# Buffers of its own for the first groups and the last tiles, weight pieces four slots apart, and other slots for the routing's counting matmuls

**Profile.** How to read it: one execution, slowest core, us unless ns; L and a number is a source line. 1 busy time by engine, 2 the same in 40 slices (tenths; PEclk the granted TensorE clock), 3 DMA queues, 4 the chain that set the end, 5 groups by cost and what they waited for, 6 DMA issues and landing times. The chain is left out here.

```text
span 2730.5 us, 86870 instructions
## 1 busy us (share of the span) xinstructions
PE 2599.8 (95%) x38404; PEld 1759.9 (64%) x38469; DVE 2011.8 (74%) x3013; ACT 1713.0 (63%) x2259; POOL 690.2 (25%) x492
## 2 busy tenths in 40 slices
PE   4899999998899999999999999999999999999995
PEld 3566666665566666666666666666666666666664
DVE  6899989999988853433433334348999999999995
ACT  6777767765676655544554555447777767677663
POOL 3111121111777710000000000003253444444313
PEclk8999999999999999999999999999999999999997
DMA  3356566322555432332323322111353343334322
GB/s 105 96 133 140 139 141 146 89 60 82 168 153 145 135 78 72 95 95 71 102 82 83 103 65 66 51 45 37 82 89 89 85 88 88 74 72 90 63 47 38
DMA packets 405417, 251.34 MB, mean 92 GB/s; under 512 B 291432, under 2 KB 369200, under 8 KB 404784
## 3 DMA queue, kind: packets, MB, share of 16 engines
q1 hardware_dynamic: 383536, 203.82, 29.3%
q0 software_dynamic: 21504, 41.96, 7.2%
HBM read 65.32 MB, written 121.63 MB: 68 GB/s over the span
## 5 line engine op out<-in xcount | busy, mean ns | idle before, releaser
L1214 DVE TENSOR_TENSOR arena<-arena 128x1024 bf16<-128x1024 f32 (+1 forms) x1032 | 1217.3, 1210 | 116.1 <-ACT arena L863 114.1
L863 ACT ACTIVATE arena<-pair 128x1024 f32<-128x1024 f32 (+1 forms) x1032 | 1011.3, 1017 | 410.0 <-PE pair L643 407.0
L643 PE MATMUL pair<-qT,kT 64*128 64x512 f16 x6144 | 771.6, 379 | 36.0 <-ACT arena L863 29.2
L662 PEld LDWEIGHTS bank<-vhl,arena 128*128 128x128 bf16 x8192 | 543.6, 99 | 183.5 <-issue 176.3
L662 PE MATMUL bank<-vhl,arena 128*128 128x65 bf16 x8192 | 648.6, 193 | 0.2 <-issue 0.2
L664 PE MATMUL bank<-vhl,arena 128*128 128x64 bf16 x8192 | 645.9, 195 | 0.0
L664 PEld LDWEIGHTS bank<-vhl,arena 128*128 128x128 bf16 x8192 | 547.1, 97 | 7.3
L1263 POOL TENSOR_TENSOR q_small<-q_small,minus_half 128x8 f32<-128x8 f32 x64 | 150.3, 2348 | 1317.2 <-DVE q_small L1121 1316.8
L643 PEld LDWEIGHTS pair<-qT,kT 64*128 64x128 f16 x6144 | 255.1, 94 | 328.4 <-ACT arena L863 66.3
L870 ACT ACTIVATE h_f<-pair,b1T 128x512 f32<-128x512 f32 x320 | 218.9, 684 | 377.7 <-PE pair L687 377.2
L701 PE MATMUL bank<-w_hl,arena 128*128 128x256 bf16 x3840 | 426.9, 273 | 0.4
(11 more groups left out here) (191 smaller groups left out, 1745.3 us busy)
## 6 DMA issues: line engine op xcount, KB each, us to landing
routed_rows<-h_f SPq DMA_DIRECT2D x80, 256.0 KB, 2.9
expert_rows<-att SPq DMA_DIRECT2D x40, 512.0 KB, 2.8
raw<-in_L_ffn_w SPq DMA_DIRECT2D x32, 512.0 KB, 4.3
q_rows<-qhl SPq DMA_DIRECT2D x60, 256.0 KB
o_rows<-o_hl SPq DMA_DIRECT2D x56, 256.0 KB, 2.3
xn_rows<-s_hl SPq DMA_DIRECT2D x16, 512.0 KB, 3.3
out<-in_L_attn_x SPq DMA_DIRECT2D x16, 512.0 KB, 4.2
out<-w_lo POOLq DMA_DIRECT2D x64, 128.0 KB
```

The lines of the kernel that those rows point to most:

```text
L643: t = nc.tensor.matmul(into, kT[g // BG % 2][rows, k_part, keys], qT[g % 2][rows, h // 2 * 2 + q_part, :], start=(k_part + q_part == 0), s ...
L662: nc.tensor.matmul(bank[:, at:at + DH + 1], p_top[:, s, cols, 1], V[:, kb, 0:DH + 1], start=(kb == 0 and qb == 0), stop=False, skip_group_ ...
L863: nc.scalar.activation(p_f32[:, n % NP, columns(n)], pairs[n % 2][:, columns(n)], ACT.Exp).then_inc(exped, 1)
L1214: nc.vector.tensor_tensor(p_lo[:, n % NP, c], p_f32[:, n % NP, c], p_top[:, n % NP, c, 1], ALU.subtract).then_inc(lowed, 1)
```

**Timings so far.**

| what | value |
|---|---|
| median time of 3 runs | 2737.29 us (2734.51 to 2742.35) |
| time of the profiled execution | 2732.32 us, its span 2730.5 us |
| PE busy (matmul) | 2599.8 us, 95% |
| DVE busy | 2011.8 us, 74% |
| ACT busy | 1713.0 us, 63% |
| POOL busy | 690.2 us, 25% |
| PE busy in 0 to 50 and 50 to 100 us | 20.02 and 39.66 us |
| PE busy in 600 to 650, 650 to 700, 700 to 750 us | 42.57, 42.35 and 42.78 us |
| DVE busy in the same three | 46.69, 49.45 and 43.71 us |
| PE busy in 2650 to 2700 us and in the rest to 2730.5 us | 43.51 and 8.38 us |
| ACT instructions of one early group and its q tile, by the timeline | 2.07 + 1.06 + 1.92 + 1.15 + 0.69 + 0.69 + 0.65 us, and two copies of 1.0 us |

**Computes.**

```python
xn = layernorm(x)                                   # x: (4, 2048, 256) f32
# s: attention on layernorm(xn) * norm_g; 8 heads of 64, one k and v for all heads
q = l2norm(xn2 @ Wq) * 4;  k = l2norm(xn2 @ Wkv[:, :64]) * 4;  v = xn2 @ Wkv[:, 64:]
s = layernorm(softmax(q k^T) v @ Wout) * out_norm_g
# g: 8 experts, top 2 of them by xn @ wr.T, at most 2560 tokens each (dispatch by a running count)
y_e = gelu(xn[rows of e] @ w1[e] + b1[e]) @ w2[e] + b2[e]      # w1: 256x1024, w2: 1024x256
g = silu(sum over a token's kept experts of gate * y_e)
out = x + s * g
```

**Change tried.** The first four groups take their own k/v buffers and the first four tiles their own q buffers, laid over space that is not yet in use, and the waits on the sibling before go. Their slots move. The last four tiles take their own buffers for the rest of the split and the transposed output; their splits stand one slot apart, and their combinations begin before the post slots. `combine` has four gather and work buffers in place of two. Pieces of experts' weights stand four slots apart in place of three, with casts two slots later; the output weights' piece moves to slot 30; the counting matmuls, the scatters and the first weights move by 2 to 6 slots.

```diff
-    S_AT = [3 * g for g in range(BG)] + [...]
+    S_AT = [4 * g for g in range(BG)] + [...]
-    KV_AT = [12 + 6 * g for g in range(BG)]
+    KV_AT = [12 + 4 * g for g in range(BG)]
-    Q_AT = [12 + 6 * j for j in range(GT)]
+    Q_AT = [12 + 4 * j for j in range(GT)]
...
-            at = experts_at + 4 * j if g == XG else place["post", 0, 0] + 1 + 6 * j
-            O_SPLIT.append(at + 1)
+            at = experts_at + 4 * j if g == XG else place["post", 0, 0] + 3 * j
+            O_SPLIT.append(at + 1 if g == XG else place["post", 0, 0] + 1 + j)
             O_TURN.append(at + 4)
-            O_PROJECT.append(at + 7)
+            O_PROJECT.append(at + (7 if g == XG else 8))
...
-    C_AT = [base[XG + 1] + 20 + 13 * t if t < EARLY else O_SPLIT[t] + 8 if t // GT in BY_PE else
-            base[t // GT + 1] + 34 + 12 * (t % GT) for t in range(NT)]
+    C_AT = [base[XG + 1] + 20 + 13 * t if t < EARLY else place["post", 0, 0] - 4 + 4 * (t % GT) if t // GT == NG - 1
+            else base[t // GT + 1] + 34 + (9 if t // GT == NG - 2 else 12) * (t % GT) for t in range(NT)]
...
-    SCATTER_AT = [R_AT + 45 + s + s // 3 for s in range(TOP_K * NT)]
+    SCATTER_AT = [R_AT + 49 + s + s // 3 for s in range(TOP_K * NT)]
-    W_AT = [R_AT + 46, R_AT + 62] + [...]
+    W_AT = [R_AT + 50, R_AT + 66] + [...]
...
+        def o_rest_of(t):
+            return cut(flat(s_hl[0], BF16), t % GT, [INNER]) if t // GT == NG - 1 else o_hl[0][:, 1, :]
+        def oT_of(t):
+            last = cut(flat((s_hl[1], xT_out)[t % GT // 2], BF16), t % 2, [2 * IC, P])
+            return last if t // GT == NG - 1 else cut(flat(o_hl[1], BF16), 0, [2 * IC, P])
...
-        y_got = [cut(flat(w1_lo[0], F32), i, [TOP_K, D]) for i in range(2)]
+        y_got = [cut(flat(buf, F32), i, [TOP_K, D]) for buf in (w1_lo[0], w1_hi[0]) for i in range(2)]
+        c_work = [cut(flat(buf, F32), i, [2 * D]) for buf in (w1_hi[1], w2_hl[0]) for i in range(2)]
...
+        first_kv = [flat(w2_hl[g // 2], F32)[:, g % 2 * 1024:(g % 2 + 1) * 1024] for g in range(BG)]
+        first_q = [arena[:, 6144 * (j + 1):6144 * (j + 2)].bitcast(F32) for j in range(GT)]
+        # kv_of, kn_of, khl_of, qf_of, qn_of, qhl_of: these for the first four, the old buffers after
...
-        PIECE_AT = [3, 3, 7] + [W_AT[e] + 3 * k for e in range(E) for k in range(4)]
+        PIECE_AT = [3, 3, 30] + [W_AT[e] + 4 * k for e in range(E) for k in range(4)]
...
             def route():    # TensorE
-                    yield from clock.at(R_AT + 20 + 3 * k)
+                    yield from clock.at(R_AT + 22 + 7 * k)
...
             def weights(p):    # ScalarE; VectorE the same with 4 for 2
-                yield from clock.at(PIECE_AT[p] + 1)
+                yield from clock.at(PIECE_AT[p] + (3 if p >= 3 else 1))
...
             def prepare_kv(g):    # ScalarE
-                act.wait_ge(k_scaled, g)
-                act.wait_ge(v_split, g)
+                if g >= BG:
+                    act.wait_ge(k_scaled, g)
+                    act.wait_ge(v_split, g)
...
             def project_out(t_id):    # VectorE; ScalarE the like
-                    dve.wait_ge(o_turned, by_pe(t_id))
-                    for i in range(2):
-                        dve.wait_ge(o_stored[i], 16 * (u // 2))
-                    rest = o_rest
+                    if g == XG:
+                        dve.wait_ge(o_turned, by_pe(t_id))
+                        for i in range(2):
+                            dve.wait_ge(o_stored[i], 16 * (u // 2))
+                    rest = o_rest_of(t_id)
```

More of the change, by code:

```diff
@@ L163, in build_program @@
     base = [place["scores", first_step(g)] for g in range(NG)]
-    S_AT = [3 * g for g in range(BG)] + [base[0] + 24 * (g - BG) - 1 for g in range(BG, NG)]
+    S_AT = [4 * g for g in range(BG)] + [base[0] + 24 * (g - BG) - 1 for g in range(BG, NG)]
     S_SHIFT, S_NORM, S_HI, S_LO, S_STORE, S_TURN, S_LOGITS = [
         [early] * BG + [late] * (NG - BG) for early, late in ((3, 5), (4, 7), (5, 9), (6, 11), (9, 12), (9, 15), (12, 28))]
-    KV_AT = [12 + 6 * g for g in range(BG)]
+    KV_AT = [12 + 4 * g for g in range(BG)]
     KV_AT += [base[g - BG] + 22 for g in range(BG, NG)]
     EARLY_K_TURN, EARLY_Q_TURN = 9, 11
-    Q_AT = [12 + 6 * j for j in range(GT)]
+    Q_AT = [12 + 4 * j for j in range(GT)]
     for t in range(GT, NT):
@@ L197, in build_program @@
     R_AT = S_AT[-1] + S_LOGITS[-1] + 2
-    SCATTER_AT = [R_AT + 45 + s + s // 3 for s in range(TOP_K * NT)]
+    SCATTER_AT = [R_AT + 49 + s + s // 3 for s in range(TOP_K * NT)]
     assert all((at - base[0]) % 4 != 1 for at in SCATTER_AT)
-    W_AT = [R_AT + 46, R_AT + 62] + [place["hidden", NQ * (e - 1), 0] + 14 for e in range(2, E)]
+    W_AT = [R_AT + 50, R_AT + 66] + [place["hidden", NQ * (e - 1), 0] + 14 for e in range(2, E)]
     def by_pe(t_id):
@@ L279, in build_program @@
         moving = [cut(flat(buf, F16), i, [2 * D]) for buf in (xT_out, s_hl[0]) for i in range(4)]
-        c_work = [sb(f"c_work{i}", [P, 2 * D], F32) for i in range(2)]
         kv_f = sb("kv_f", [P, GT, W], F32)
@@ L289, in build_program @@
         qhl = sb("qhl", [P, H // 2, 2, 2, DH], F16)
-        q_his, q_los = qhl[:, :, 0, :, :], qhl[:, :, 1, :, :]
         xT = sb("xT", [P, 2 * DC, S], F16)
@@ L298, in build_program @@
         o_hl = [sb(f"o_hl{i}", [P, 2, INNER], BF16) for i in range(2)]
-        o_rest, oT = o_hl[0][:, 1, :], cut(flat(o_hl[1], BF16), 0, [2 * IC, P])
+        def o_rest_of(t):
[3 more added lines that the diff above has]
+            return last if t // GT == NG - 1 else cut(flat(o_hl[1], BF16), 0, [2 * IC, P])
         o_small = sb("o_small", [P, 16], F32)
@@ L330, in build_program, with kv_of, kn_of, khl_of @@
         wr_sb, b1_sb = start_f32[0:E, 0:D], start_f32[0:E * FC, D:D + P]
+        first_kv = [flat(w2_hl[g // 2], F32)[:, g % 2 * 1024:(g % 2 + 1) * 1024] for g in range(BG)]
+        first_q = [arena[:, 6144 * (j + 1):6144 * (j + 2)].bitcast(F32) for j in range(GT)]
+        def kv_of(g):
+            return first_kv[g][:, 0:GT * W].rearrange("p (j n) -> p j n", j=GT) if g < BG else kv_f[:, :, :]
+        def kn_of(g):
+            return cut(flat(w1_hi[0], F32), g, [GT, DH]) if g < BG else k_n[:, :, :]
+        def khl_of(g):
+            return first_kv[g][:, GT * W:2 * GT * W].bitcast(F16).rearrange(
+                "p (j k a b) -> p j k a b", j=GT, k=2, a=2) if g < BG else khl[:, :, :, :, :]
+        def qf_of(t):
+            return first_q[t][:, 0:INNER].rearrange("p (h n) -> p h n", h=H) if t < GT else q_f[:, :, :]
+        def qn_of(t):
+            return first_q[t][:, INNER:2 * INNER].rearrange("p (h n) -> p h n", h=H) if t < GT else q_n[:, :, :]
+        def qhl_of(t):
+            return first_q[t][:, 2 * INNER:3 * INNER].bitcast(F16).rearrange(
+                "p (a k b n) -> p a k b n", a=H // 2, k=2, b=2) if t < GT else qhl[:, :, :, :, :]
         att_top = [flat(a, BF16).rearrange("p (j c t) -> p j c t", j=GT, t=2) for a in att]
@@ L398, in build_program @@
         c_loaded = [sem(f"c_loaded{i}") for i in range(2)]
-        y_gathered = [sem(f"y_gathered{i}") for i in range(2)]
+        y_gathered = [sem(f"y_gathered{i}") for i in range(4)]
         x_copied = sem("x_copied")
@@ L552, in prepare_kv @@
                             t = nc.tensor.transpose(view[:, (k * GT + j) * P:(k * GT + j + 1) * P],
-                                                    khl[:, j, k, :, :].rearrange("p a b -> p (a b)"), ident16[:, :])
+                                                    khl_of(g)[:, j, k, :, :].rearrange("p a b -> p (a b)"), ident16[:, :])
                     t.then_inc(k_turned_early, 1)
@@ L582, in prepare_q @@
                         t = nc.tensor.transpose(view[:, h * P:(h + 1) * P],
-                                                qhl[:, h // 2, h % 2, :, :].rearrange("p a b -> p (a b)"),
+                                                qhl_of(t_id)[:, h // 2, h % 2, :, :].rearrange("p a b -> p (a b)"),
                                                 ident16[:, :])
@@ L590, in project_out @@
                 if g in BY_PE:
-                    turned = oT
+                    turned = oT_of(t_id)
                     yield from clock.at(O_TURN[t_id])
@@ L602, in project_out @@
                             cols = slice(c * P, (c + 1) * P)
-                            part = o_rest[:, cols] if k else att_top[g % 2][:, j, cols, 1]
+                            part = o_rest_of(t_id)[:, cols] if k else att_top[g % 2][:, j, cols, 1]
                             t = nc.tensor.transpose(view[:, (k * IC + c) * P:(k * IC + c + 1) * P], part,
@@ L787, in prepare_kv @@
                 act.wait_ge(kv_projected, g + 1)
-                act.wait_ge(k_scaled, g)
-                act.wait_ge(v_split, g)
+                if g >= BG:
+                    act.wait_ge(k_scaled, g)
+                    act.wait_ge(v_split, g)
                 act.wait_ge(s_rstd, g + 1)
                 for j in range(GT):
```

(58 more changed lines are left out.)

**After the run.** Change in run time: -1.1%.

The kernel after takes 2707.93 us (median of 4 runs, 2705.72 to 2711.56) against 2738.56 us for the kernel before, timed beside it (4 runs, 2734.51 to 2742.35). The ratio is 0.9893 with a 95% interval of 0.9875 to 0.9911, so 24 to 34 us less.

A forecast was written before the change was run, and what follows sets the result against it. TensorE's matmuls, busy for 2599.8 of 2730.5 us, were taken to bound the kernel. Gains of 10 + 8 + 5 = 23 us off 2737.3 gave 2714 us, with 2699 to 2730 us holding it 8 times in 10.

The forecast's parts named there:

- the end: From 2700 us on, last four tiles: own buffers, with gathers and tanh done earlier, give about 10 us.
- the routing: Between 600 and 750 us, where TensorE loses 22 us: later casts and other slots win about 8 us.
- the start: First groups' k/v copies, 12.5 us apart: three intervals can lose at most 7 us; 5 us taken as gain.
- the term for the cadence: Last four tiles: 3 us from tile to tile in place of 6.3, over three intervals, about 10 us.
- the two mechanisms: Between 600 and 750 us: most of ScalarE's 8.4 us weight-load stand and the counting matmul's 4.2 us go.

**Why the prediction was right, and which of its terms were not.**

The forecast was 2714 us within 2699 to 2730, from 10 us at the end, 8 at the routing and 5 at the start. Measured were 2707.93 us, inside the range, and a gain of 30.6 us between the medians (24 to 34 by the interval) where 23 were forecast. That the sum came so near is in part luck: the end gave 3.4 us more than its term, the routing less than its own, and the start's gain came another way than forecast.

**The main cause is the end, with 13.4 of the 30.6 us.** The last four tiles no longer pass one by one through a shared buffer for the split's rest and one for the transposed output, and their expert rows are gathered before they are needed. From the last exponent to the end of the span the kernel before took 44.59 us and the kernel after 31.23. With the end changed alone that stretch took 31.36 us and the kernel 2722.35 us, against 2735.72 for the kernel before beside it: 13.4 us by the trace and by the medians. With the own output buffers and their closer slots, and the gathers still in two buffers and begun only after the last attention steps, it took 34.89 us: 9.7 of the 13.4 us. Buffers and slots were not tried apart.

**The end was sized too small.** Forecast were three intervals of 3 us in place of 6.3, some 10 us. The 6.3 us were a wait of GpSimd for a variance that ended at 2665.69 us, ahead of the last four tiles; their own such waits took 1.8 to 4.9 us, and that their cadence, 6.6 us, was so near is luck. The starts of the four tiles' statistics show 19.66 us from first to fourth before and 11.15 after, 3.7 us from tile to tile, 8.5 us less. With the own output buffers and the gathers in two buffers it was 9.76 us, 3.3 us a tile, so the term for the cadence was right: 9.9 us for 10 forecast. The forecast had no term for what follows the last tile: from its statistics to the end it took 15.9 us before, 16.1 us in that kernel and 11.2 with the whole change, where the last tile's gathers no longer come after its projection. That is the other 4.7 us. The 3.7 us a tile hold a loss: the four gathers of the last two tiles stood ahead of the first tile's variance root in GpSimd's in-order queue, and VectorE waited 4.05 us for it.

**At the routing, one of the two mechanisms held.** That the first counting matmul would no longer stand for the side bank was right: the wait that follows it fell from 4.2 to 1.0 us, the clock no longer fell to about 0.8 of its rate around it, and the stretch of 16 exponents around it took 32.13 us in all three kernels with the new slots and 36.6 to 38.0 us in the five without. That later casts would end ScalarE's stand for a weight load was wrong. It stood for 8.4 us before and 7.5 us after, and with wider spacing and later casts alone for 7.1 us. The load is late since SyncE's in-order queue issues eight DMA transposes of attention output before it, which hold the queue for 10.7 to 12.3 us in the profiles of all eight kernels that ran; the load is issued 0.04 to 1.7 us after them. In the kernel after its buffer had been free for 8.9 us by then. The Trainium skill says that DMAs issued from several engines run on the same 16 DMA engines, and that a second issuing engine "only saves the sequencer's issue time" (Trainium Kernel Development and Optimization, Key Constraints). Here that issue time was not small: the transposes held the queue for 11.8 us, and the load then took 4.8 us from its own issue. Moving the load to another queue or ahead of the transposes was not tried, and how much of the 4.8 us the shared engines cost (busy to 91% and more from 696 to 704 us) is not shown. About 2 us of the 4.5 won were lost again by the time that the first weights were in. In the kernel after, TensorE did nothing from 696 to 700 us and ran at half the clock (0.50) from 700 to 708 us; the kernel before has such a hole too, from 708 to 712 us, with half the clock (0.51) from 712 to 716 us and 1.00 behind it. That the longer stretch at half the clock is the loss is not shown by a run of its own. By the traces the routing's part stayed at 2 to 3 us where 8 were forecast. Timed alone it was 5.8 us between the medians, with an interval of 3 to 8.

**The start's size was about right and its mechanism wrong.** The forecast took the 12.5 us between the first two groups' k/v copies for the cadence of all three intervals and let the own buffers shorten it. In the kernel before the other two intervals were 7.8 and 5.6 us, and first to fourth copy went from 25.9 to 27.6 us. Nothing was won between the groups. The first copy came 3.9 us earlier. Timelines show what stood ahead of it. VectorE no longer made the second group's statistics before the first group's shift (the term of the layer norm that ScalarE waits for), so ScalarE normalized the first group at 9.00 us in place of 11.66. VectorE made the remainder of that group's split at 13.59 us in place of 15.67, no longer behind the third group's statistics. And ScalarE no longer cast the output weights (1.04 us) before it copied the first transposed tokens. With the start alone the first exponent ended at 62.95 us, against 68.3 us on average in six profiles without it (65.12 with the whole change), and the kernel took 2730.34 us against 2735.72. The new slots and the own buffers were not separated, so that it was the slots is argued from the order, not shown.

**What stays open.** The three parts timed alone add up to 13.4 + 5.4 + 5.8 = 24.6 us between the medians, the whole change gave 30.6 us against four runs of before; against the 21 and 19 later runs of before its median would be 27.8 and 28.6 us less. The intervals of the parts (7 to 16, 3 to 8 and 3 to 8 us) and of the whole (24 to 34) allow that they simply add up; whether the parts help each other by a few us is not settled. The profiles account for 13.4 at the end, about 3 at the routing and about 4 at the start, some 20 us. Not settled either is the 3.8 us (1 to 6) that the wider spacing of the pieces gives in the timing, with no trace of it in its profile.

**What to carry to other kernels.**

In a serial tail, lay out each tile's chain and count what follows the last tile as well as the cadence: buffers of one's own for four tiles and early gathers took 13 us off 44.6. Before moving the consumer of a late load to a later slot, look at the queue that issues the load, because a load that stands behind other DMAs' issue arrives no sooner. Read the cadence of a pipelined start from all of its intervals, since the first one also holds the other groups' work.

**What was not expected of the hardware.**

Eight DMA transposes occupied SyncE's queue for 10.7 to 12.3 us, 1.3 to 1.5 us each; in the kernel after the weight load behind them was issued 8.9 us after its buffer was free. A plain load of 512 KB beside them held the queue for 0.5 us.

A short stand of TensorE cost more than its length where the clock fell behind it. The 2.01 us wait at 2314 us in the profiled execution of before was followed by a clock of 0.69 and 0.50 over the next 4 us, and 16 steps took 3.6 us longer than with the change; the wait for the side bank shrank by 3.2 us, and its stretch by 4.5. None of the other seven profiles has more than 1.03 us of this wait at that place, so it is no trait of the kernel before. A difference of 3 us between two single profiles has to be located before it is believed.
